# Query rows stored in their final layout, and a new order of work around three attentions

## The edit

Five edits. The query parts are stored in the layout in which they are read: `q_rows`, [2, 48, 16, 512], every repeated run written out, six stores by SyncE and six by ScalarE, each behind the part it stores. Four DMAs of 48 rows load them: heads 0 and 1 of both halves, for which the phase waits, and the other 14 heads, for which TensorE waits at the first maximum of head 2 (`rest_rows`). In the windowed attention TensorE's scores of a pair are split in two, with a value product and a turn between; `pair_out` goes ahead of the mask on VectorE; ScalarE's copies come one step earlier in its list, behind the exponentials. In the cross attention the value projections come behind every second of four maxima, none ahead of the first; the copy of a head's sums moves from VectorE to ScalarE, ahead of the exponential that follows the head's last tile; and VectorE takes all maxima in one sequence, then the key terms.

```diff
@@ windowed_attention, TensorE
-                    scores(s)
+                    scores(s, 0)
                 if s >= 2:
                     values(s - 2, 0)
                     turn(s - 2, 1)
+                if s < NPAIR:
+                    scores(s, 1)
+                if s >= 2:
                     values(s - 2, 1)
@@ windowed_attention, VectorE
             for s in range(NPAIR + 3):
+                if s >= 3:
+                    pair_out(s - 3)
                 if s < NPAIR:
                     mask_and_maximum(s)
-                if s >= 3:
-                    pair_out(s - 3)
                 if 1 <= s <= NPAIR:
                     normalise_pair(s - 1)
@@ windowed_attention, ScalarE
-            for s in range(NPAIR + 2):
-                if s >= 2:
-                    copies(s - 2, 0)
+            for s in range(NPAIR + 1):
                 if s < NPAIR:
                     exps(s, 0)
-                if s >= 2:
-                    copies(s - 2, 1)
+                if s >= 1:
+                    copies(s - 1, 0)
                 if s < NPAIR:
                     exps(s, 1)
+                if s >= 1:
+                    copies(s - 1, 1)
@@ query_terms, ScalarE and SyncE
+            if q_rows is not None:
+                for p, ready in enumerate((high, middle, low)):
+                    act.wait_ge(ready, 2)
+                    store_query_rows(act, q_rows, part, p, 1, stored)
...
             for p, ready in enumerate((high, middle, low)):
                 sp.wait_ge(ready, 2)
-                sp.dma_start(q_parts[:, p], part[p][:]).then_inc(stored[p], 16)
-            for p in range(NPART):
-                sp.wait_ge(stored[p], 16)
...
+                store_query_rows(sp, q_rows, part, p, 0, stored)
+            sp.wait_ge(stored, 16 * (NPART if q_rows is None else 2 * NTERM))
+            if q_rows is not None:
+                for half in range(2):
+                    load_query_rows(sp, rows_of, q_rows, half, 0, 2).then_inc(fetched, 16)
+                for half in range(2):
+                    load_query_rows(sp, rows_of, q_rows, half, 2, H).then_inc(rest_fetched, 16)
+                sp.wait_ge(fetched, 32)
+
+def store_query_rows(engine, q_rows, part, p, half, stored):
+
+    for r in range(K_RUNS[p]):
+        row = FIRST_ROW[p] + HD * r
+        engine.dma_start(q_rows[half, row:row + HD].rearrange("d h n -> h d n"), cols(part[p], half))\
+              .then_inc(stored, 16)
+
+def load_query_rows(sp, rows_of, q_rows, half, lo, hi):
+
+    return sp.dma_start(rows_of[64 * half:64 * half + KROWS, HALF * lo:HALF * hi],
+                        q_rows[half, :, lo:hi].rearrange("r h n -> r (h n)"))
@@ cross_attention, TensorE
+                    if h == 2:
+                        pe.wait_ge(k.rest_rows[layer], 32)
...
-            pe.wait_ge(acc_zeroed, 1)
-            for c in range(3):
-                value_projection(c)
             for u in range(HEAD_UNITS + LEAD):
                 max_step(u)
-                if u % 4 == 3 and u // 4 + 3 < NCHUNK:
-                    value_projection(u // 4 + 3)
+                if u % 4 == 1 and u // 4 < NCHUNK:
+                    value_projection(u // 4)
+            pe.wait_ge(acc_zeroed, 1)
@@ cross_attention, ScalarE
+            def take_values(h):
+                act.wait_ge(tile_used, NTILE * (h + 1))
+                if h >= 2:
+                    act.wait_ge(o_stored[h % 2], 16 * (h // 2))
+                act.activation(acc_s[:, h % 2, :], acc[:, 0:QBLOCK], ACT.Copy).then_inc(acc_taken, 1)
+
             for n in range(NOPS):
+                if n >= 1 and tiles_by[n - 1] % NTILE == 0 and tiles_by[n - 1] > (tiles_by[n - 2] if n >= 2 else 0):
+                    take_values(tiles_by[n - 1] // NTILE - 1)
                 slots = slots_of_op(n)
                 act.wait_ge(scores_ready, n + 1)
...
+            for h in range(tiles_by[NOPS - 2] // NTILE, H):
+                take_values(h)
@@ cross_attention, VectorE
-            dve.wait_ge(acc_zeroed, 1)
-            w = 0
-            for h in range(H):
-                if h == H - 1 and ahead is not None:
-                    for c in range(NCHUNK):
-                        next_key_terms(c)
-                last = next((n for n in range(NOPS) if tiles_by[n] >= NTILE * (h + 1)), NOPS - 1)
-                while w < entries_through(last):
-                    take_entry(w)
-                    w += 1
-                take_values(h)
+            for w in range(NENTRY):
+                take_entry(w)
+            if ahead is not None:
+                for c in range(NCHUNK):
+                    next_key_terms(c)
```

More of the change, by code:

```diff
@@ L96, in __init__ @@
         self.steps = 0
+        self.rest_rows = [ctx.enter_context(nc.semaphore(f"rest_rows_{n}")) for n in range(3)]
         self.first_keys = [ctx.enter_context(nc.semaphore(f"first_keys_{n}")) for n in range(3)]
@@ L679, in _, with scores @@
         def _(pe):
-            def scores(p):
-                if p >= 1:
+            def scores(p, c):
+                if p >= 1 and c == 0:
                     pe.wait_ge(masked_ready, 2 * p)
-                for t in range(QT):
+                for t in range(4 * c, 4 * (c + 1)):
                     for par in range(2):
@@ L691, in scores @@
                                        start=True, stop=True)
-                mm.then_inc(scores_ready, 1)
+                if c == 1:
+                    mm.then_inc(scores_ready, 1)
             def turn(p, c):
@@ L894, in gated_ffn, with query_terms @@
                                                       in1=cols(k.x, n), op0=ALU.add, op1=ALU.add))
-def query_terms(k, src, w, bias, q_parts, rows_of=None):
+def query_terms(k, src, w, bias, q_parts, q_rows=None, rows_of=None, rest_fetched=None):
     nc = k.nc
@@ L911, in query_terms @@
         low = sem("low")
-        stored = [sem("stored") for _ in range(NPART)]
+        stored = sem("stored")
         fetched = sem("fetched")
@@ L949, in _ @@
                 sp.wait_ge(ready, 2)
-                sp.dma_start(q_parts[:, p], part[p][:]).then_inc(stored[p], 16)
-            for p in range(NPART):
-                sp.wait_ge(stored[p], 16)
[L953 to L961, removed]
+                if q_rows is None:
+                    sp.dma_start(q_parts[:, p], part[p][:]).then_inc(stored, 16)
+                    continue
+                store_query_rows(sp, q_rows, part, p, 0, stored)
[14 more added lines that the diff above has]
+                        q_rows[half, :, lo:hi].rearrange("r h n -> r (h n)"))
 def key_value_terms(k, src, tk, ni, wk, bk, wv, bv_row, k_parts, vb, qb, q_parts,
@@ L1732, in take_entry @@
                                       negate=True).then_inc(head_max, 1)
[L1734 to L1738, removed]
             def next_key_terms(c):
@@ L1848, in program @@
         q_parts = nc.dram_tensor("q_parts", [H, NPART, HD, N], BF16).ap()
+        q_rows = nc.dram_tensor("q_rows", [2, KROWS, H, HALF], BF16).ap()
         k_parts = [nc.dram_tensor(f"k_parts_{n}", [H, NPART, HD, M], BF16).ap() for n in range(3)]
@@ L1864, in attend @@
                 vb = scope_tools(k, c2)[0]("values", [P, H, NTILE, WV])
-                query_terms(k, src, k.w[prefix + w[0]], bq, q_parts, rows_of=qb)
+                query_terms(k, src, k.w[prefix + w[0]], bq, None, q_rows, qb, k.rest_rows[layer])
                 cross_attention(k, layer, base, qb, vb, k_parts[layer], o_whole, k.w[prefix + w[1]], ahead)
```

## The computation

```python
q = (x @ Wq + bq).reshape(b, t, NUM_HEADS, HEAD_DIM)
k = (inp @ Wk + bk).reshape(b, s, NUM_HEADS, HEAD_DIM)
v = (inp @ Wv + bv).reshape(b, s, NUM_HEADS, HEAD_DIM)
attn = jnp.einsum('bthd,bshd->bhts', q, k)
attn = jax.nn.softmax(attn / jnp.sqrt(jnp.float32(HEAD_DIM)), axis=-1)
out = jnp.einsum('bhts,bshd->bthd', attn, v).reshape(b, t, DIM)
```

## Where the time went without the edit

| | us |
|---|---|
| median of 3 runs | 4291.36 (4289.76 to 4299.0) |
| the profiled execution | 4295.77 |
| its span, first to last instruction | 4294.0 |
| VectorE busy | 3432.7 (80%) |
| TensorE busy | 3623.7 (84%) |
| ScalarE busy | 2790.2 (65%) |
| GpSimd busy | 230.6 (5%) |
| mean granted TensorE clock | 0.906 of 2.4 GHz |

### One profiled run, no edit

How to read it: one execution, slowest core, us unless ns; L and a number is a source line. 1 busy time by engine, 2 the same in 40 slices (tenths; PEclk the granted TensorE clock), 3 DMA queues, 4 the chain that set the end, 5 groups by cost and what they waited for, 6 DMA issues and landing times. The chain is left out here.

```text
span 4294.0 us, 85387 instructions
## 1 busy us (share of the span) xinstructions
PE 3623.7 (84%) x35064; PEld 1221.9 (28%) x35126; DVE 3432.7 (80%) x3358; ACT 2790.2 (65%) x3989; POOL 230.6 (5%) x196
## 2 busy tenths in 40 slices
PE   5675799999999927999999997289848999999995
PEld 2352322222222212222222222045422222222221
DVE  4322799999999618999999995389949999999972
ACT  0431288888888813888888886145515888888884
POOL 3000000000000000000000000234400000000000
PEclk9657599999999966999999999599958999999998
DMA  3102011111110140111111102300011011101100
GB/s 99 47 1 45 13 22 19 27 27 21 21 27 15 48 61 12 27 19 22 27 27 21 20 15 59 71 11 6 3 22 25 15 27 27 27 14 27 27 4 21
DMA packets 56293, 114.79 MB, mean 27 GB/s; under 512 B 10594, under 2 KB 46306, under 8 KB 50946
## 3 DMA queue, kind: packets, MB, share of 16 engines
q1 hardware_dynamic: 55940, 109.79, 14.4%
HBM read 84.16 MB, written 25.50 MB: 26 GB/s over the span
## 5 line engine op out<-in xcount | busy, mean ns | idle before, releaser
L1727 DVE TENSOR_REDUCE chunk_max<-max_scores 128x2 f32<-128x988 f32 (+1 forms) x2496 | 2790.7, 1179 | 157.4 <-PE max_scores L1597 122.0
L1708 ACT ACTIVATE probs<-scores 128x512 f32<-128x512 f32 (+1 forms) x3231 | 2452.9, 808 | 550.0 <-PE scores L1623 527.3
L1650 PE MATMUL values_sum<-probs,values 128*9 128x256 f32 x19584 | 1376.2, 383 | 26.7 <-DVE values_sum_s L1738 18.5
L1623 PE MATMUL scores<-queries,key_ring 49*128 49x512 bf16 x4800 | 1230.9, 385 | 44.5 <-ACT probs L1708 11.8
L1597 PE MATMUL max_scores<-key_ring,queries 48*128 48x494 bf16 (+1 forms) x4992 | 982.1, 391 | 130.0 <-DVE chunk_max L1727 114.4
L1650 PEld LDWEIGHTS values_sum<-probs,values 128*9 128x9 f32 x19584 | 376.9, 89 | 794.0 <-issue 572.4
L1623 PEld LDWEIGHTS scores<-queries,key_ring 49*128 49x128 bf16 x4800 | 305.8, 94 | 640.3 <-ACT probs L1708 537.0
L1597 PEld LDWEIGHTS max_scores<-key_ring,queries 48*128 48x128 bf16 x4992 | 241.0, 94 | 821.9 <-DVE chunk_max L1727 543.3
L1317 ACT ACTIVATE probs<-scores 128x512 f32<-128x512 f32 x256 | 138.0, 590 | 105.3 <-PE scores L1269 105.3
L1689 ACT ACTIVATE values<-scores 128x512 f32<-128x512 f32 (+2 forms) x45 | 25.1, 565 | 239.8 <-PE scores L1607 227.0
L1343 DVE TENSOR_REDUCE chunk_max<-max_scores 128x1024 f32 (+1 forms) x128 | 155.0, 1214 | 26.8 <-PE max_scores L1225 26.6
(11 more groups left out here) (190 smaller groups left out, 1713.1 us busy)
## 6 DMA issues: line engine op xcount, KB each, us to landing
key_ring<-k_parts SPq DMA_DIRECT2D x96, 300.2 KB
key_ring<-k_parts SPq DMA_DIRECT2D x96, 200.1 KB
key_ring<-k_parts SPq DMA_DIRECT2D x96, 100.1 KB
k_parts<-queries SPq DMA_DIRECT2D x72, 128.0 KB, 2.4
o_whole<-values_sum_s SPq DMA_DIRECT2D x48, 128.0 KB, 7.3
k_parts<-k_part SPq DMA_DIRECT2D x36, 128.0 KB, 2.4
queries<-q_parts SPq DMA_DIRECT2D x36, 128.0 KB
context<-in_ctx_t SPq DMA_DIRECT2D x1, 3202.0 KB, 17.2
```

Source lines behind the costliest of these rows:

```text
L1623: return pe.matmul(sc[:, g % 3, :], keys(rows, h, P * t, P * (t + 1)), qb[rows, q], start=True, stop=True)
L1650: mm = pe.matmul(acc[32 * b:32 * b + WV, 0:QBLOCK], vb[rows, h, t, :], pr[rows, slot, QBLOCK * (b % 2):QBLOCK * (b % 2 + 1)], start=(t == ...
L1708: act.activation(pr[:, a % RING:a % RING + b - a, :], sc[:, a % 3:a % 3 + b - a, :], ACT.Exp)\
L1727: dve.tensor_reduce(mx[:, h % 2, c, :, j], mxb[:, w % 2, :, 0:width], AX.X, ALU.max)\
```

## On the chip

Faster: a run takes 2.5% less time than it did.

The changed kernel took 4186.62 us (median of 4 runs, 4180.31 to 4188.51), the kernel before on the same chip 4290.56 (4285.91 to 4299.0): a ratio of 0.9753, interval 0.9734 to 0.9772. The forecast was 4200.4. The profiled execution took 4188.51 us (span 4186.7) against 4295.77 (4294.0): 107.3 us of span to find.

| stretch (the three layers added, where there are three) | before | after | gain | forecast |
|---|---|---|---|---|
| windowed attention, first mask to last copy of a result | 169.0 | 162.3 | 6.7 | 7 |
| first query store to the memset of the sums | 89.4 | 33.1 | 56.3 | 51 |
| memset to the first turn of maxima into rows | 225.4 | 219.3 | 6.1 | 6 |
| first turn to last turn (the main loop) | 2760.5 | 2723.1 | 37.5 | 27 |
| sum | | | 106.6 | 91 |

What follows compares the result with a forecast made beforehand. VectorE and TensorE, each busy 748 of 782 us, were taken to bound the cross attentions. Savings of 51 + 7 + 6 + 27 = 91 from 4295.77 gave 4204.8, less 4.4 for the median of timed runs 4200.4; range 4165 to 4255.

Steps and rivals of the forecast that it cites:

- S + 12.7: Query stage: the memset of the sums comes 12.7 us after the first query store, saving 51 us over three layers.
- S + 7.9: Query stage: the last store lands 7.9 us after the first store begins, the middle of two estimates.
- S + 6.9: Query stage: ScalarE's sixth store lands 6.9 us after the first store begins, without a DMA engine limit.
- S + 9.0: Query stage: last landing 9.0 us after the first store if DMA engines take one 128 KB store per 0.60 us.
- ring of 20.5: Windowed attention: one pair takes 20.5 us instead of 22.2, with GpSimd's normalising last to arrive; 7 us saved in all.
- 0.65 per head: Cross attention: moving the sums' copy to ScalarE saves 0.65 us per head over 42 heads, 27 us.
- gap of 0.38: Cross attention: VectorE's idle gap following its copy of the sums, taken as 0.38 us per head, vanishes.
- 0.06 for ScalarE: Cross attention: 0.06 us per head charged for ScalarE's copy of the sums, given its slack of 10 us per head.
- (a): Query stage: long loads delay the short ones, so the query-row change gives about nothing; 4251 us, chance 0.08.
- (b): Cross attention: ScalarE's copy stalls the scores, 2.2 us per head, 98 us for 45 heads; 4325 us, chance 0.05.
- (c): Cross attention: TensorE is the next bound, so moving the sums' copy gives nothing; 4227 us, chance 0.10.
- (d): Windowed attention: the clock rises, halving TensorE's 13.9 us share in six pairs, 42 us more; 4159 us, chance 0.04.

Runs made afterwards that it cites:

- the one-queue kernel: Changed kernel with all twelve query-row stores on SyncE; first store to memset took 13.22, 13.43 and 13.60 us, 7.2 more in all.
- two edits: Changed kernel with both reciprocals ahead of VectorE's normalising (20.1 us per pair); changed kernel with normalising ahead of the next pair's mask (4149.58 us).
- the quarters: Changed kernel with each value product at an attention's start cut into four matmuls, one behind each maximum: 4166.79 us, ratio 0.9705.
- the first edit alone: Kernel before with only the query rows stored expanded on two queues and loaded 48 rows at a time, heads 0 and 1 apart: 4233.03 us, ratio 0.9871.

## Afterwards

### Why the prediction was right, and where its sizes were off

The forecast of 4200.4 lies 13.8 us above the result: each mechanism was as told, and two terms were too small.

**Query rows: 56.3 for 51.** The term S + 12.7 is S + 11.0. The step that failed is the middle between the bounds for the last store, S + 7.9: the loads began at S + 6.94, by the bound without a limit of the DMA engines. That it lies just on that bound is luck. ScalarE's queue began 0.76 us sooner than assumed, at S + 0.74, since it issues beside its own copy; its issues took 0.67 us (4.00 over 6) rather than 0.60, 0.38 in all by its sixth store, and that store landed 2.80 behind its issue, not 2.4. Stores of two queues did land 0.2 to 0.5 us later than those of one, but all twelve landed within 4.7 us, where one per 0.60 would need 6.6. The rest of the difference is a landing of 2.2 instead of 2.6 and two issues at 0.43 (1.71 over 4). The bounds of this part do not follow from its own terms: S + 6.9 in place of S + 7.9 gives 54 us, not 57, and issues of 1.2 us on ScalarE move the last landing to S + 9.9 (five times 0.6 behind S + 6.9), which gives 45, not 38. The measured 56.3 lies within the stated 57 and outside that 54. The sentence of the Trainium skill (DMA: Bandwidth & Descriptors, "Issuing engines are not separate DMA queues"), that a second queue saves only issue time, agrees with the 2.4 us a layer that the one-queue kernel lost; the inference drawn from it in the forecast, that S + 9.0 would be nearer, was wrong, because here the issue time was what ended last.

**Windowed attention: 6.7 for 7.** The ring of 20.5 and GpSimd as the last to arrive both showed in the trace and under two edits. The forecast stopped one question short: why VectorE has its normalising behind the mask at all, with 14 us idle ahead of it.

**Maxima ahead of products: 6.1 for 6.** The first reduce at 0.49 and the gaps of 1.04 came as told. That the sum is so close is luck: the layers gave 3.6, 1.2 and 1.3 us instead of 2 each, the same kernel run again gave 8.1 in all, and both steps were off in the other layers, as VectorE's timeline shows at the start of the second layer in the kernel before:

```profile
1603.61 0.48 DVE L1765 MEMSET values_sum<- 128x512 f32 x1 [24.78 <-PEq L125]
1610.28 4.47 DVE L1727 TENSOR_REDUCE chunk_max<-max_scores 128x2 f32<-128x988 f32 x4 [6.19 <-PE max_scores L1597]
1615.04 4.47 DVE L1727 TENSOR_REDUCE chunk_max<-max_scores 128x2 f32<-128x988 f32 x4 [0.29 <-PE max_scores L1597]
...
1637.05 8.84 DVE L1727 TENSOR_REDUCE chunk_max<-max_scores 128x2 f32<-128x988 f32 x8 [1.03 <-PE max_scores L1597]
```

The first reduce gained 6.2 there (6.67 to 0.49) instead of 5.1, and the gaps grew by 4.6 instead of 3.1 (8.55 to 13.15 in all), because three of the ten products had less than 1.04 behind them (0.29, none inside the eight reduces, and 0.71), and after nearly all have it. Both steps were read in the first layer alone. Whether a product leaves a gap goes by the granted clock, as two products at the start of the changed kernel's first attention show (TensorE's timeline, then a window around the second):

```profile
414.79 2.07 PE L1631 MATMUL scores<-squares,context 128*128 128x128 f32 x8
...
420.08 1.16 PE L1631 MATMUL scores<-squares,context 128*128 128x128 f32 x8
```

```profile
418.00:421.00 3.00, 1.61 (x12) 1.11 (x12) 3.00 (x4) 0.00 (x0) 0.00 (x0) 1.00 0.00 0
```

The first ran at 0.50 and left a gap of 1.04; the second ran at 1.00 and lies inside the eight reduces without a gap from 417.43. In every layer of the kernel before, of the changed kernel and of its repeat, the products between maxima that left no gap are those that ran in 1.03 to 1.17 us while the clock was up. Each such rise takes about 1.1 us off a layer (73.84 to 71.59 us for two of them); the changed kernel had two in its first layer and none in the others, its repeat one, one and two.

**Sums by ScalarE: 37.5 for 27.** The term of 0.65 per head is 0.89. What failed is the gap of 0.38: it was taken from two copies, one without a gap and one with 0.68, and these are two of a cycle of three whose first reaches 1.95. All 42 heads give 0.63. The copy's 0.33 was right (VectorE's busy time in the loops fell from 2641.4 to 2627.1 us, 0.34 per head), and the 0.06 for ScalarE is not contradicted. A head went from 61.3 us to 60.5 (2760.5 and 2723.1 over 45) where 61 and 60.4 were listed, a difference of 0.6 like the term itself.

**The rivals.** (a) is out: two loads were waited for 0.9 us, all four 10.1. (b) is out: ScalarE waited 8.5 us over all 48 heads for the values, at most 0.4 at once within the main loops, and the copy made twice moved little. (c) is out: the head became shorter by about what VectorE saved. (d) did not come in the changed kernel.

### What to carry to other kernels

When a wait recurs once per block, add it up over all blocks before pricing it: two samples of a cycle of three missed a quarter of the gain. In a ring of several engines, look for the engine that idles ahead of its first step and move there whatever does not need that step; here swapping two calls gave 32 us where three rearrangements had given 7. A long piece of work between short ones on an engine with slack is better cut to the size of the slack, and then its own pace must be counted as well.

### What the runs showed of the hardware

**VectorE and GpSimd in turns.** With both normalising at once, GpSimd's first operation took 1.55 us instead of 1.04 and VectorE's second 1.27 instead of 0.42, as if each had waited for the other's whole operation (GpSimd's spans are rough in the profile): GpSimd's first ends at 291.97, VectorE's second 0.28 us behind it, at 292.25. The Trainium skill, SBUF — State Buffer, section "SBUF: two separate sides", says that the two engines share a pair of ports under an exclusive lock that an operation of VectorE with two inputs from SBUF takes too; these rows agree with it.

**A clock that stays low under unbroken work.** With the normalising ahead of the mask TensorE was busy 40.00 of 40 us in the windowed stage at a granted clock of 0.50, the lower of its levels (1.2 GHz), and with the quarters in place 66 of 68 us at 0.50; in the main loops it is 0.99. The Trainium skill, TensorE: Matmul & The Clock Gate, Part 1, has sustained activity release the higher level; these stretches do not show it. Float32 as such does not keep the clock low: the products with the values, the largest group of the main loops, are float32 too, and ahead of the windowed stage the changed kernel had

```profile
53.00:107.00 54.00, 52.01 (x122) 22.28 (x120) 39.94 (x62) 0.00 (x0) 39.35 (x32) 1.00 0.00 1
```

with nothing but float32 products of 128x512 on TensorE. What sets the low stretches apart was not tested, so the cause stays open. Within the windowed stage the clock does rise now and then: in the kernel with the first edit alone the last 20 us of the windowed stage had

```profile
320.00:340.00 20.00, 13.33 (x216) 8.88 (x208) 5.12 (x10) 6.38 (x20) 1.61 (x2) 0.76 0.01 2
```

and the old code of that stage took 162.6 us there instead of 169.0. A difference of 6 us in this stage is thus only to be believed where the clock is the same.
